# Placing batch 0's offset convolutions and first broadcasts among the last key blocks of an attention stage

### Which function is being tuned?

```python
x = x + proj(attention(qkv(group_norm(x))))        # 8 heads of 16, 1024 keys
...
dy1, dx1 = build_offset(conv2d(x, w_tm1, b_tm1), conv2d(x, w_tr1, b_tr1))
out = deform_conv(x, dy1, dx1, w_dc1)              # bilinear samples at 9 taps, then 1x1
out = jax.nn.relu(group_norm(out, g1, be1, GROUPS))
dy2, dx2 = build_offset(conv2d(out, w_tm2, b_tm2), conv2d(out, w_tr2, b_tr2))
out = deform_conv(out, dy2, dx2, w_dc2)
out = jax.nn.relu(group_norm(out, g2, be2, GROUPS) + residual)
```

### What was edited?

Two convolutions go from the fourth and fifth block of the last half step to the third and fourth, the first `y` products from the seventh to the fifth, `py` from the seventh to the sixth, and `px` from the eighth to the seventh. The waits for the weights go with them. The order of the jobs stays as it was, and with it their banks.

```diff
@@ BESIDE
     (1, 1): [("proj", 0, 0), ("proj", 0, 1)],
-    (1, 2): [],
-    (1, 3): [("conv", 0, 0)],
-    (1, 4): [("conv", 0, 1)],
-    (1, 5): [],
-    (1, 6): [("y", 0, 0, 0), ("y", 0, 0, 1), ("py", 0, 0)],
-    (1, 7): [("px", 0, 0)]}
+    (1, 2): [("conv", 0, 0)],
+    (1, 3): [("conv", 0, 1)],
+    (1, 4): [("y", 0, 0, 0), ("y", 0, 0, 1)],
+    (1, 5): [("py", 0, 0)],
+    (1, 6): [("px", 0, 0)]}
@@ step
-                        if (half, kt) == (1, 3):
+                        if (half, kt) == (1, 2):
                             pe.wait_ge(coefs_ready, 12)
                             pe.wait_ge(conv_in, STEP)
-                        if (half, kt) == (1, 5):
+                        if (half, kt) == (1, 4):
                             pe.wait_ge(wdc_in, 2 * STEP)
                         make(BESIDE.get((half, kt), ()))
```

### What did one profiled run look like?

The page is one execution under the profiler, slowest core; times in us unless marked ns, Lnnn a source line. Parts: engine busy times, 40 slices in busy tenths (PEclk is TensorE's granted clock), DMA queues, the critical chain, the costliest instruction groups (busy, mean ns, idle before and its releaser), DMA issues.

```text
span 478.4 us, 7853 instructions
## 1 busy us (share of the span) xinstructions
PE 417.5 (87%) x3038; PEld 178.0 (37%) x3038; DVE 337.5 (71%) x478; ACT 232.7 (49%) x460; POOL 55.6 (12%) x114
## 2 busy tenths in 40 slices
PE   0757899998999999999996699989998999998990
PEld 0341112221222212222221455556655674566770
DVE  7677999897988899773233865767775686568723
ACT  1221047877787888775459401391418320851211
POOL 6130041450000000450100003000100001000000
PEclk9975569999999999999998789999999999999996
DMA  4199536572200000003000000000000000000101
GB/s 130 40 255 261 106 77 188 143 216 77 51 17 3 1 3 1 2 1 101 0 1 1 1 0 1 1 1 1 2 1 1 1 2 0 2 1 1 46 1 48
DMA packets 9564, 21.43 MB, mean 45 GB/s; under 512 B 3387, under 2 KB 5115, under 8 KB 8500
## 3 DMA queue, kind: packets, MB, share of 16 engines
q1 hardware_dynamic: 5652, 9.51, 7.9%
q0 software_dynamic: 2256, 7.57, 5.6%
q10 hardware_dynamic: 1616, 3.81, 2.7%
HBM read 13.41 MB, written 7.41 MB: 44 GB/s over the span
## 4 chain that ended last, share of the span: by engine, by line
PE 65%; DVE 19%; ACT 8%; DMA 4%; issue 2%; ACTq 1%; SPq 0%; DVEq 0%
PE ps L1354 14%; DVE mx L847 12%; PE ps L1260 11%; PE ps L1199 10%; PE ps L1188 10%; PE ps L1174 5%; PE ps L1245 4%; ACT arena L696 4%; ACT arena L700 2%; PE ps L1268 2%; PE ps L1299 2%; DMA arena<-k_rows 2%; PE ps L1303 1%; PE ps L1277 1%; DMA arena<-max_rows 1%
## 5 line engine op out<-in xcount | busy, mean ns | idle before, releaser
L670 ACT ACTIVATE arena<-ps 128x512 f32<-128x512 f32 x256 | 137.8, 599 | 67.6 <-PE ps L1188 67.0
L847 DVE TENSOR_REDUCE mx<-ps 128x1 f32<-128x1024 f32 x128 | 149.6, 1217 | 20.3 <-PE ps L1181 17.4
L1354 PE MATMUL ps<-arena 128*128 128x140 f32 (+9 forms) x576 | 80.4, 295 | 6.6 <-DVE arena L1013 6.6
L1188 PE MATMUL ps<-arena 98*128 98x512 bf16 x256 | 78.8, 390 | 7.7 <-ACT arena L670 6.4
L686 ACT COPY arena<-ps 128x512 f32<-128x512 f32 x32 | 18.8, 587 | 121.7 <-PE ps L1260 121.7
L1354 PEld LDWEIGHTS ps<-arena 128*128 128x128 f32 x576 | 69.9, 196 | 13.4 <-DVE arena L1013 7.8
L1199 PE MATMUL ps<-arena 128*32 128x512 f32 x512 | 69.1, 613 | 0.1
L1260 PE MATMUL ps<-wdc_sb,flat 128*32 128x256 f32 x1024 | 61.9, 382 | 0.0
L1174 PE MATMUL ps<-arena 64*128 64x512 bf16 x128 | 47.6, 425 | 8.9 <-DVE mx L847 5.4
L1188 PEld LDWEIGHTS ps<-arena 98*128 98x128 bf16 x256 | 16.0, 98 | 80.2 <-ACT arena L670 65.8
L1260 PEld LDWEIGHTS ps<-wdc_sb,flat 128*32 128x32 f32 x1024 | 30.1, 110 | 26.3 <-issue 9.5
(11 more groups left out here) (139 smaller groups left out, 342.1 us busy)
## 6 DMA issues: line engine op xcount, KB each, us to landing
q_rows<-arena SPq DMA_DIRECT2D x12, 128.0 KB, 4.5
k_rows<-arena ACTq DMA_DIRECT2D x12, 128.0 KB, 5.2
arena<-q_rows SPq DMA_DIRECT2D x2, 768.0 KB, 6.3
arena<-k_rows ACTq DMA_DIRECT2D x2, 768.0 KB, 9.4
q_rows<-arena POOLq DMA_DIRECT2D x12, 128.0 KB, 3.6
arena<-q_rows POOLq DMA_DIRECT2D x2, 768.0 KB, 6.0
k_rows<-arena POOLq DMA_DIRECT2D x12, 128.0 KB, 4.9
arena<-k_rows POOLq DMA_DIRECT2D x2, 768.0 KB, 5.7
```

What stands on the lines that cost most here:

```text
L670: nc.scalar.activation(probs[:, u % PBUF, :], ps[:, SCORE_BANKS[(g * 2 * UNITS + u) % len(SCORE_BANKS)], :], ACT.Exp, scale=float(HD) ** - ...
L847: nc.vector.reduce_max(mx[:, i:i + 1], ps[:, buf:buf + 2, :], AX.XY).then_inc(max_taken, 1)
L1188: nc.tensor.matmul(ps[:, SCORE_BANKS[n % len(SCORE_BANKS)], :], k_stack[g][0:STACK + 2, head_cols(j, kt * 128, 128)], q_stack[g][0:STACK + ...
L1354: last = nc.tensor.matmul(image[:, lo - ACC_BASE[k]:hi - ACC_BASE[k], a:z], weights, s, start=False, stop=False)
```

### How long did it take before?

| | |
|---|---|
| median of 3 runs | 487.53 us (486.95 to 490.0) |
| the profiled execution's own time | 480.17 us |
| its span in the profile | 478.4 us |
| mean granted TensorE clock | 0.938 |
| TensorE matmuls busy | 417.5 us, 87% |
| VectorE busy | 337.5 us, 71% |
| ScalarE busy | 232.7 us, 49% |
| chain that ended last | TensorE 65%, VectorE 19%, ScalarE 8%, DMA 4% |

### What was predicted before the run?

The prediction took ScalarE's queue in the last half step to set the end: 4.4 us of waits against 3.3, so +1.1 us, with up to 1 us possibly won back. It forecast 488.6 us, range 486.4 to 490.8.

### What happened to the run time?

The kernel now needs 0.69% more time.

| | before | with the change |
|---|---|---|
| median of 21 runs | 485.25 us | 488.66 us |
| ratio, 95% interval | | 1.0069 (1.0044 to 1.0094) |
| profiled execution, its span | 480.17, 478.4 us | 488.66, 486.8 us |
| mean granted TensorE clock | 0.938 | 0.929 |

The kernel became 0.69% slower, 3.4 us (2.1 to 4.6). The two profiled executions differ by 8.5 us, because the one of before was shorter than any of those 21 runs, so its rows are those of an unusually quick execution; 1.95 us of that had already arisen before the third block of the last half step, ahead of anything that moved.

A forecast was written before the change was run, and what follows sets the result against it.

The forecast's parts named there:

- What sets the end: Last half step of attention: pass 0 starts behind VectorE, which follows ScalarE's broadcasts, so ScalarE's queue sets the end.
- The convolutions, zero: Blocks of the last half step: the offset convolutions lengthen one block instead of another, at zero cost.
- The waits: ScalarE's waits in the last half step, up to the second row broadcast: 4.4 us against 3.3, so +1.1 us.
- The y pair's wait: ScalarE's wait for the y pair in the last half step: stays, 1.8 us.
- py's: ScalarE's wait for py: the py matmuls wait for their block's values, about 0.5 us.
- the copy's: ScalarE's wait ahead of the final copy of attention's output, as the last values have nothing to hide behind: about 1.0 us.
- the second stall: TensorE stalls a second time, about 1.7 us, as px stands ahead of the eighth block's exponentials.
- px's wait: ScalarE's wait for px, after TensorE's 3.22 us stall moves from the eighth block to the seventh: about 1.1 us.
- All that follows shifts with it: Everything after the last half step only shifts with ScalarE's added waits, +1.1 us.
- The way to slower: Two stalls could keep the seventh and eighth blocks slow for 3 to 4 us more, 492.5 us; slower by over 1%: 0.07.
- The total: Whole kernel: 488.6 us, range 486.4 to 490.8; within 1% 0.89.

The follow-up runs named there:

- second comparison: The change itself, unaltered, run again beside the kernel before on the same chip: 489.06 us against 484.26, ratio 1.0105.

### Why was the prediction right in its total and wrong in what carries it?

The main cause of the 0.69%: px, the broadcast of the column offsets, which ScalarE takes out of PSUM, was put ahead of the eighth block's exponentials. With px alone put back the kernel took 484.34 us against 484.66 before (ratio 0.9985, 0.9955 to 1.0016), while the change measured 1.0069 and, in a second comparison, 1.0105. The loss has two parts: ScalarE waits longer, and TensorE then runs more of the following work at half its clock (1.2 GHz). With TensorE's waits filled by matmuls that nobody reads, the change fell to 0.9978 of before, and the old kernel, filled likewise, stood at 0.9972.

- **What sets the end.** The prediction said that pass 0 starts when ScalarE is through its queue, and that the change only alters ScalarE's waits. That held: the same copies and broadcasts ran, and the second row broadcast came 1.62 us later, all of it waits.
- **The convolutions, zero.** Moving the convolutions and the y pair alone gave 0.9982 (0.9949 to 1.0016). That held for the total. In the execution profiled the second row broadcast still came 1.20 us later than before, as px waited 2.07 us behind work at half clock.
- **The waits, forecast 4.4 against 3.3 us, +1.1.** They came to 5.2 against 3.6, +1.6. The y pair's wait (1.77), py's (0.55), the copy's (1.14) and the second stall (1.58) came within 0.15 us of the forecast. The mis-sized term is px's wait, 1.78 us for 1.1: the clock fell 0.5 us after the long stall's end, the value matmuls took 1.87 us and px's 1.03; with the stall filled they took 1.07 and 0.60, and px waited 0.56. A second wait of 0.33 us of before had not been counted. Before, px waited 1.18 us: the clock fell 1.1 us after that stall's end, and the eight values right behind it took 1.26:

```profile
254.41 1.26 PE L1199 MATMUL ps<-arena 128*32 128x512 f32 x8
```

- **"All that follows shifts with it".** This is the step that failed. In the profiled executions pass 0 took 12.11 us instead of 10.99 from its first accumulation to its second, and the first two jobs of pass 3 took 7.4 us instead of 4.2, behind the same wait of 1.37 us. In an execution with five matmuls that nobody reads in that one wait, the shortest of its 12, they took 4.2 us again. The median of the 12 was 486.37 us, against 489.06 for the change beside it, and still 0.63% above before (0.32 to 0.94).
- **The way to slower.** It named half clock in the seventh and eighth block, 3 to 4 us more, from value matmuls that took 1.94 us after the long stall. Those were the last eight, behind px's matmuls. With the change the stall and the half clock behind it came in the seventh block, where they had come in the eighth before, but the clock was back at 1.00 for the last values (16 in 2.19 us). The cost of the clock lay further on.
- **The total.** 488.66 us lies in the range partly by luck: the three runs behind 487.53 us were high, and over 21 runs the kernel before took 485.25. With the +1.1 forecast from there it would have been 486.4; the measured step is three times as large.

Not every execution of the change is long. Runs above 486.5 us were 16 of 21 and 5 of 6 with the change, 18 of 73 before, 3 of 12 with px back, 5 of 12 with the five matmuls ahead of pass 3, none of 12 with the convolutions and the y pair alone, and none of 24 with the waits filled. These shares do not tell where the time went: in the eight profiled executions the third block's exponentials of the last half step, ahead of all that moved, began anywhere from 230.5 to 234.7 us.

What goes with the slow start of pass 3 can be read at pass 0, 152 us ahead of it. From pass 0's second accumulation to pass 3's first all eight profiled executions took 152.0 us. What differs is where the clock came back to 1.00 in pass 0, in the kernel before and then with the change (the granted clock is the last figure but two of a line):

```profile
278.00:280.00 2.00, 2.00 (x16) 0.53 (x17) 1.11 (x3) 0.00 (x0) 0.00 (x0) 0.74 0.00 0
280.00:282.00 2.00, 2.00 (x31) 1.29 (x23) 2.00 (x5) 0.58 (x1) 0.00 (x0) 1.00 0.00 0
```

```profile
282.00:284.00 2.00, 2.00 (x12) 0.40 (x12) 0.98 (x3) 0.00 (x0) 0.00 (x0) 0.50 0.00 0
284.00:286.00 2.00, 2.00 (x29) 0.88 (x21) 1.73 (x4) 0.00 (x0) 0.00 (x0) 0.75 0.00 0
```

Read in stretches of 0.1 us, it rose at 279.05 us before and at 285.00 with the change, where the second accumulation began at 281.23 and 285.93. Before, and with the convolutions and the y pair alone, that is 2.2 and 2.1 us ahead of this accumulation, and pass 3 ran at 1.00. In both executions of the change and in the one with px back it rose 0.7 to 1.0 us ahead, and in each of them it fell 153.6 us after that rise, just behind pass 3's wait. In the three executions with matmuls in that wait it rose 0.8 to 1.1 us ahead as well, and did not fall. So a late rise at pass 0 goes with the slow start of pass 3 in all five executions that had the wait unfilled. Whether it brings it, how the place of px sets it, and how often each kernel meets it, no run tested alone.

The Trainium skill, TensorE: Matmul & The Clock Gate, Part 1, says that the throttle's cycle is not tied to a kernel's start, so that one kernel meets it at different points from run to run. The traces agree as far as they go: in four executions that run the same instructions up to there, the clock fell 0.1, 0.3, 0.5 and 0.6 us after the end of the seventh block's stall, and the same wait of 1.37 us was followed by full clock in the execution profiled before and by half clock in both of the change.

### What carries over to other kernels?

Before moving a job ahead of another engine's last block of work, ask what that block's wait will then hide behind: px's broadcast of 2.07 us ran beside the last values (1.94 us) before; ahead of the last block it brought a second stall of 1.58 us and a wait of 1.14 us ahead of the copy of attention's output. Where TensorE already pauses, a shift of a microsecond or two can go with other work at half clock, so a forecast of "the rest only shifts" needs the granted clock of every later pause beside it, and a range for it. Matmuls that nobody reads, shorter than the pause, separate the two parts of a loss: here they took 4.4 us off the change.

### What did the runs show of the hardware that was not expected?

- Behind a wait of 1.37 us the granted clock stood at 0.50 for 6.8 of the next 8 us in three of the five profiled executions that had it unfilled (3.2 us lost); waits of 0.84 us ahead of passes 1 and 2 were followed by full speed (2.38 us for the first accumulation) in all six that had them.
- With five matmuls of together 1.25 us inside that wait the clock stayed at 1.00 in all three executions profiled with them, though the clock had risen in pass 0 as late as in those where it then fell.
- A slow stretch costs only what is not waited for next: at pass 0 the first accumulation took 4.43 us before and 2.38 us filled, and VectorE's reciprocal ended the wait behind it at the same time, 5.45 us after the accumulation had begun.
